# Decoder of two attention blocks and an MLP on eight cores: a new order of the steps, and another division of copies and subtractions

**Trace summary.** How to read it: one execution, slowest core, us unless ns; L and a number is a source line. 1 busy time by engine, 2 the same in 40 slices (tenths; PEclk the granted TensorE clock), 3 DMA queues, 4 the chain that set the end, 5 groups by cost and what they waited for, 6 DMA issues and landing times. The chain is left out here.

```text
span 420.7 us, 8839 instructions; the slowest of 8 cores (415.4 to 420.7 us)
## 1 busy us (share of the span) xinstructions
PE 404.1 (96%) x3142; PEld 358.4 (85%) x3142; DVE 269.1 (64%) x692; ACT 243.5 (58%) x636; POOL 130.2 (31%) x155
## 2 busy tenths in 40 slices
PE   7999999999999999799999999999979999999994
PEld 6998988898789888688998898797858798999983
DVE  1775667576686666758899869897984435351126
ACT  3656766434664635667779676877858463322240
POOL 3236360202220422012163024308493488050000
PEclk9999999999999999989999999999989999999998
DMA  7923463172061355915573747275842460000101
GB/s 217 312 74 102 139 214 100 52 199 79 27 190 38 100 133 139 246 39 149 150 204 110 212 104 183 75 192 186 223 130 62 125 239 5 0 2 0 51 0 51
DMA packets 23260, 51.04 MB, mean 121 GB/s; under 512 B 3568, under 2 KB 8880, under 8 KB 23216
## 3 DMA queue, kind: packets, MB, share of 16 engines
q1 hardware_dynamic: 23216, 50.47, 42.1%
HBM read 36.72 MB, written 1.15 MB: 90 GB/s over the span
## 5 line engine op out<-in xcount | busy, mean ns | idle before, releaser
L995 ACT ACTIVATE probs<-scores,small 128x256 f32<-128x256 f32 x192 | 95.1, 505 | 61.7 <-DVE small L1203 41.3
L300 PE MATMUL job<-region,ring 128*128 128x256 f32 x960 | 125.2, 285 | 1.6 <-DVE ring L1063 1.6
L1066 POOL TENSOR_TENSOR ring<-stage,ring 128x1024 fp32r<-128x1024 f32 x28 | 67.8, 2426 | 177.5 <-ACT ring L939 177.2
L300 PEld LDWEIGHTS job<-region,ring 128*128 128x128 f32 x960 | 118.5, 191 | 3.7 <-DVE ring L1063 1.8
L864 PE MATMUL probsT<-narrow,probs 128*128 128x128 f32 x384 | 56.8, 277 | 0.4 <-ACT pT L1003 0.4
L1211 DVE CUSTOM_DVE_ANT_0 scores<-scores,mask_add 128x256 f32<-128x256 f32 x128 | 51.5, 443 | 6.0 <-PE scores L853 5.5
L300 PE MATMUL job<-ring,region 128*128 128x256 f32 x384 | 51.7, 286 | 0.0
L864 PEld LDWEIGHTS probsT<-narrow,probs 128*128 128x128 f32 x384 | 44.6, 142 | 4.8 <-issue 1.6
L300 PEld LDWEIGHTS job<-ring,region 128*128 128x128 f32 x384 | 47.7, 191 | 0.2
L939 ACT ACTIVATE ring<-stage 128x1024 fp32r<-128x1024 f32 (+1 forms) x39 | 40.6, 1041 | 2.6 <-PE job L300 2.4
L300 PE MATMUL job<-ring,oT_hi 128*128 128x512 f32 x128 | 41.1, 402 | 0.9 <-issue 0.9
(11 more groups left out here) (119 smaller groups left out, 537.8 us busy)
## 6 DMA issues: line engine op xcount, KB each, us to landing
stage<-in_w SPq DMA_DIRECT2D x47, 512.0 KB, 4.0
pack<-nat SPq DMA_DIRECT2D x96, 128.0 KB, 2.4
rows_sb<-in_rows SPq DMA_DIRECT2D x3, 768.0 KB, 7.2
stage<-in_acts SPq DMA_DIRECT2D x4, 512.0 KB, 4.1
inv_rep<-bounce SPq DMA_DIRECT2D x16, 128.0 KB, 4.2
inv_rep<-bounce SPq DMA_DIRECT2D x32, 64.0 KB, 2.2
rows_sb<-in_acts SPq DMA_DIRECT2D x2, 512.0 KB, 11.3
x<-in_x SPq DMA_DIRECT2D x2, 512.0 KB, 12.0
```

What stands on the lines that cost most here:

```text
L300: mm = pe.matmul(out, lhs[a], rhs[b], start=first and n == 0, stop=last and n == 2)
L995: act.activation(probs[:, g % 3, t, :], scores_ps[g % 2][:, t * S:(t + 1) * S], ACT.Exp, bias=neg_max[:, g % 2, t:t + 1], scale=rstd[:, b, ...
L1066: ins = eng.tensor_tensor(lo[:, rest], raw[:, rest], hi[:, rest], ALU.subtract)
```

**Starting point.**

| | before |
|---|---|
| time, median of 3 (us) | 422.06 (422.02 to 426.08) |
| profiled execution, its own time (us) | 422.5 |
| its span on the slowest core (us) | 420.7 |
| spans of the eight cores (us) | 415.4 to 420.7 |
| TensorE busy (us, share) | 404.1, 96% |
| TensorE busy in the stretch from 280 to 320 us, and its clock | 36.19 of 40 us, 0.96 |
| VectorE busy | 269.1, 64% |
| ScalarE busy | 243.5, 58% |
| GpSimd busy | 130.2, 31% |
| granted TensorE clock, mean | 0.988 |

**Computes.**

```python
# x, ctx: (16, 256, 512); per core b = 2, so 2 x 256 rows of 512
def L0(x, ctx):                      # 16 heads of 64
    n = x * rsqrt(mean(x * x) + 1e-6) * norm_w
    q, k, v = heads(n @ wq), heads(ctx @ wk), heads(ctx @ wv)
    return x + merge(softmax(q @ k.T) @ v) @ wo
def mha(a, c, mask):                 # 16 heads of 32, with biases
    s = where(mask == 0, -1e9, (q @ k.T) / sqrt(32))
    return merge(softmax(s) @ v) @ wo + bo
def L1(x, ctx):
    x = layernorm(x + mha(x, x, tgt_mask))      # "sa"
    x = layernorm(x + mha(x, ctx, src_mask))    # "ca"
    return layernorm(x + relu(x @ w1 + b1) @ w2 + b2)   # 512 -> 2048 -> 512
out = L1(L0(x, ctx), ctx)
```

**Patch.** Only the string PLAN is changed. Every step of it stands in the new string once, as before, but nearly all of them are at other places. Twelve pieces go from `+` to `*` (cT0, k2, k4, k5, q5, q6, wo1, wo4, w1.5, w2.5, w2.6, w2.7) and seven from `*` to `+` (cT2.0, k6, q4, v2, v5, v6, v7), so VectorE subtracts 22 pieces instead of 17. Of the 96 copies of a transposed P, VectorE makes 36 instead of 46 and ScalarE 60 instead of 50. `PT_DVE`, `DVE_LO`, the job numbers and the order of loads are worked out from the string.

```diff
@@ PLAN (the steps named here; the others are laid anew in the same manner) @@
-+cT0 k0a *k0 f0 *q0 *xT0 k0b *v0 f1 sumsq0 f2 q0a q0b v0a *xT1 v0b f3 *cT1 e0
-s0
-s1 q1a e1 q1b rms0 sumsq1 k1a k1b
-s2 +k1 t0
-s3 t1 e2 v1a v1b p0.0 r0 rms1 e3 +v1
+*cT0 k0a *k0 *q0 f0 *xT0 k0b *v0 sumsq0 f1 q0a f2 q0b v0a rms0 *xT1 v0b
+s0 f3 *cT1
+s1 e0 q1a sumsq1 q1b u0 k1a e1 +k1 k1b
+s2
+s3 e2 u1 rms1 v1a v1b e3 p0.0 r0
...
-s27 m5 e26 t25 e27 k7a k7b q7a out5 q7b u26 e28 v7a rep5
-s28 +v4
-s29 v7b wo5.0 e29 wo5.1 r6 +q5 p6.0 sa0.0 sa0.1 u27 e30 u28 e31
-s30
-s31 nv6 rep6 q8a q8b t29 r7 k8a mask.sa0 k8b +k5 m6 u30 v8a p6.1 p7.0 out6 u31 v8b wo6.0
-s32 wo6.1
-s33 nv7 rep7 *v5 p7.1
+s27 q7a e26 t25 m5 out5 rep5 +q4 q7b e27 k7a k7b wo5.0 u26 r6 *q5
+s28
+s29 v7a e28 v7b wo5.1 e29 +v4 p6.0 sa0.0 sa0.1 e30 e31
+s30 t27
+s31 nv6 t28 mask.sa0 rep6 k8a k8b q8a q8b t29 v8a *k5 t30 m6 t31 out6 r7 p6.1 p7.0 v8b
+s32 wo6.0 e32 wo6.1 nv7 p7.1 rep7
+s33 +v5 *wo4 e33 e34
...
-s82 +wo7 e81 +w2.0 u80 q15b e82
-s83 m13 +w2.1 p13.1 e83 wo12.1 k15a
-s84 res.ca1 out13 k15b u81 e84 wo13.0 t82
-s85 e85
-s86 wo13.1 t83 ln2.stats
-s87 e86 t84 ln2.center r14 ln2.rsqrt t85 v15a
-s88 v15b
-s89 nv14 rep14 e87 +w1.1 ln2.scale e88 t86 e89 t87 +w1.2 p14.0 u88
-s90 ffn0.0 e90
-s91 res.ffn0 ffn0.1 u89 p14.1 +w2.2
+s82 rep13 +wo7 q15a e80 e81
+s83 +w1.1 e82 +w2.0 t80 m13 q15b
+s84 p13.1 e83 out13 k15a k15b e84
+s85 t81 e85 t82 wo13.0
+s86 wo13.1 e86 t83 ln2.stats
+s87 ln2.center v15a t84 t85
+s88 ln2.rsqrt e87 r14 v15b nv14 +w2.1
+s89 rep14 ln2.scale res.ca1 e88 t86 +w1.3 u87 p14.0
+s90 e89 t88 ffn0.0 ffn0.1
+s91 e90 p14.1 u89 +w1.2 e91 t90 e92
...
-s92 e91 e92 u90 h0a
-s93 t91 m14 out14 h0b u92 p15.0
-s94 wo14.0 e93 t93 +w2.7 e94 h1a e95 +w1.3
-s95 h1b h2a u94 h2b r15
-y0 nv15 t95 wo14.1 rep15 *w2.4 +w2.3 m15 +w1.4 p15.1 out15
-y1 h3a +w1.6 h3b
-y2 wo15.0 +w1.5 +w1.7 wo15.1 h4a +w2.5 h4b +w2.6
-y3 ln3.stats ln3.center h5a ln3.rsqrt h5b
-y4
-y5 h6a h6b h7a ln3.scale h7b
-y6 ffn1.0 ffn1.1
-y7 h8a ln4.stats h8b ln4.center h9a h9b h10a h10b
-y8
-y9 h11a ln4.rsqrt h11b ln4.scale h12a h12b
-y10 h13a
-y11 h13b h14a h14b
-y12 h15a h15b ln5.stats
-y15 res.ffn1
+s92 h0a
+s93 t91 m14 out14 h0b e93 t92 +w2.2 p15.0 e94
+s94 wo14.0 h1a
+s95 h1b r15 e95 res.ffn0 u93 h2a h2b nv15 u94 rep15
+y0 *w2.7 wo14.1 t95
+y1 h3a +w1.6 +w1.4 h3b
+y2 m15 +w2.3 p15.1 out15 *w1.5 h4a h4b wo15.0
+y3 *w2.4 +w1.7 wo15.1 h5a ln3.stats h5b ln3.center h6a *w2.6 ln3.rsqrt ln3.scale *w2.5 h6b h7a
+y4 h7b
+y5 ffn1.0
+y6 ffn1.1
+y7 h8a h8b h9a h9b ln4.stats
+y8 res.ffn1 ln4.center h10a ln4.rsqrt h10b h11a h11b h12a
+y9 h12b
+y10
+y11 h13a h13b h14a h14b
+y12 h15a ln4.scale h15b ln5.stats
+y15
```

More of the change, by code:

```diff
@@ L119 @@
-s32 wo6.1
-s33 nv7 rep7 *v5 p7.1
[L121 to L160, removed]
-s74 q14a
[L162 to L168, removed]
-s82 +wo7 e81 +w2.0 u80 q15b e82
-s83 m13 +w2.1 p13.1 e83 wo12.1 k15a
-s84 res.ca1 out13 k15b u81 e84 wo13.0 t82
-s85 e85
-s86 wo13.1 t83 ln2.stats
-s87 e86 t84 ln2.center r14 ln2.rsqrt t85 v15a
@@ L191 @@
-y8
-y9 h11a ln4.rsqrt h11b ln4.scale h12a h12b
-y10 h13a
-y11 h13b h14a h14b
-y12 h15a h15b ln5.stats
+*cT0 k0a *k0 *q0 f0 *xT0 k0b *v0 sumsq0 f1 q0a f2 q0b v0a rms0 *xT1 v0b
[3 more added lines that the diff above has]
+s3 e2 u1 rms1 v1a v1b e3 p0.0 r0
+s4 t2 nv0 k2a
+s5 rep0 e4 e5 u3 +q1 k2b +v1
+s6 m0 p0.1
+s7 e6 *q2 k3a k3b u4 *k2 q2a e7 q2b r1 v2a out0 v2b +wo0 u5
+s8 u6 nv1 *k3 q3a e8 q3b v3a *wo1 t7
+s9 t8 v3b +q3 p1.0 e9 p1.1
+s10
+s11 e10 wo0.0 rep1 +v2 e11 q4a q4b u9 k4a e12
@@ new lines @@
+s12 u10 m1
+s13 k4b t11 e13 t12 e14 r2 p2.0 p2.1
+s14 nv2 wo0.1
+s15 rep2 q5a e15 q5b t13 v4a r3 v4b t14
+s16 t15 out1 nv3 e16 e17 k5a
+s17 k5b +v3 t16 wo1.0 m2
+s18 e18 k6a k6b
+s19 wo1.1 out2 r4 p3.0 p3.1 v5a
+s20 v5b rep3 wo2.0 nv4 e19 u17 u18 +cT2.0
+s21 wo2.1 e20 m3 t19 e21 q6a q6b rep4 out3 t20 e22 +wo2
+s22 p4.0 e23 m4
+s23 p4.1 wo3.0 r5 t21 u22 wo3.1 nv5
+s24 *k4 out4 +wo3 e24 v6a
+s25 v6b u23 wo4.0 e25 u24 p5.0 p5.1
+s26 wo4.1
+s27 q7a e26 t25 m5 out5 rep5 +q4 q7b e27 k7a k7b wo5.0 u26 r6 *q5
@@ new lines @@
+s28
[4 more added lines that the diff above has]
+s33 +v5 *wo4 e33 e34
+s34 k9a u32 k9b
+s35 t33 q9a u34 e35 m7 q9b out7 e36 v9a e37
+s36
+s37 v9b wo7.0 e38
+s38 u35
+s39 res.sa0 t36 e39 wo7.1 t37
+s40 r8 t38 e40 p8.0 nv8
+s41 sa1.0 sa1.1 rep8 t39 e41
+s42 t40 e42 q10a
+s43 p8.1 e43 m8 +wo5 q10b k10a out8
+s44 k10b
+s45 e44 t41 wo8.0
+s46 e45 t42 e46 u43 wo8.1
@@ new lines @@
+s47 t44 t45 p9.0 r9 e47 mask.sa1
+s48 t46 u47 nv9 v10a
+s49 e48 v10b res.sa1
+s50 rep9 +k6 e49 *q6 p9.1 +v6 e50 u48
+s51 m9 k11a k11b e51 q11a
+s52 out9 q11b t49 u50
+s53 wo9.0 wo9.1 e52
+s54 +q7 ln0.stats e53 t51 t52
+s55 ln0.center v11a u53 e54 e55
+s56 t54 v11b ln0.rsqrt
+s57 k12a ln0.scale e56 r10 k12b
+s58 p10.0 e57 nv10 t55 e58 u56
+s59 rep10 ca0.0 u57 ca0.1 p10.1
+s60 +v7 e59 *k7 t58 e60 q12a
+s61 m10 q12b out10 v12a e61 t59 v12b e62
+s62 u60 res.ca0
+s63 e63 wo10.0 t61 r11 wo10.1 mask.ca0 p11.0
@@ new lines @@
+s64 nv11 +wo6 u62 u63 e64 rep11 k13a
+s65 t64
+s66 e65 k13b q13a e66
+s67 m11 p11.1 q13b u65 out11 v13a v13b
+s68 e67
+s69 +cT2.1 e68 wo11.0 wo11.1 ln1.stats t66 e69 t67
+s70 e70 k14a
+s71 ln1.center e71 ln1.rsqrt t68 t69 p12.0
+s72 r12 e72 ln1.scale k14b nv12 t70 t71 rep12
+s73 t72 ca1.0 ca1.1 p12.1 +w1.0 e73
+s74 q14a
+s75 u73 u74 e74 e75
+s76 m12 q14b
+s77 e76 out12 t75 v14a e77 t76 e78 e79
+s78 v14b
+s79 mask.ca1 wo12.0
+s80 t77 p13.0 r13 u78 nv13 u79
+s81 wo12.1
+s82 rep13 +wo7 q15a e80 e81
```

**Predicted.** The prediction took TensorE to bound the kernel, busy 404.1 of 420.7 us. Its terms, -0.5 (ffn0.0), +1.5 (s32) and -1.5 us (small waits and clock), were summed to about -0.5 us, giving 421.5 us, range 417 to 426.5.

**After the run.** Run time stayed within half a per cent, up by 0.43%.

The new plan takes 425.18 us (median of 20 runs) where the old one takes 423.21 us beside it. The ratio is 1.0043, with a 95% interval of 1.0029 to 1.0058: it is slower by 1.8 us, more than the measurement is uncertain. In two of the 20 runs (466.5 and 445.0 us) cores ran at a much lower granted clock; such runs are left out of every ratio and of the 1.8 us (without them the median is 425.03 us). A single run's scatter is large, so most of what follows is read from all eight cores of each trace. The experiments ran on other chips, each beside the plan before, whose median there was 421.9 to 423.1 us; only ratios and differences are compared.

What follows compares the result with a forecast made beforehand.

Steps and rivals of the forecast that it cites:

- TensorE bounds the kernel, and only its idle time can change: Whole kernel: TensorE busy 404.1 of 420.7 us; only 16.6 us of idling and time lost to lower clock can move.
- The wait for the third norm, ahead of ffn0.0, gives 0 to 1 us back: Layer norm ahead of the transposes ffn0.0: of a 2.9 us wait, 0 to 1 us comes back, summed as -0.5 us.
- the two reasons given: Between wo13.1 and ffn0.0: wo13.1 comes one score closer to wo13.0, and VectorE copies one P^T less behind it.
- The 1.7 us wait for the packing of q and k is that of s32, which loses 2.4 us of cover: 1.5 us lost: First self-attention score: wo6.0 moves behind s32, cover shrinks 2.4 us, the wait may grow as much; summed as +1.5 us.
- Small waits and clock give 1.5 us, as VectorE and GpSimd are relieved: Start and busy middle: small waits shrink by 1 to 2 us, clock included; summed as -1.5 us.
- The relief: Off the path: VectorE subtractions add 5.6 us, ten copies of 0.68 us go; GpSimd is freed of 5 x 2.4 us.
- ffn1.0 still just fits behind the norm: Last part: ffn1.0 comes about 14 us of matmuls behind wo15.1 instead of 22; the norm took 10.2 us plus 0.7.
- The other side of no change, 427 us, by the covers ahead of s32 and ffn1.0: Both shorter covers open whole, each followed by low clock: 427 us; slower by over 1% was given 0.21.

**Why the prediction was wrong.**

The prediction was 421.5 us, 0.6 us less than before, with 417 to 426.5 us as its range. The kernel became 1.8 us slower, 425.18 us: inside the range, but it moved the other way.

The main cause of the loss is one wait of TensorE, 1.04 us on all eight cores, ahead of y5 (one of the MLP's second products), for the low part of the weight piece w2.5. The new plan has VectorE subtract it behind ln3.scale, for which VectorE stands idle 2.1 us until GpSimd has the reciprocal root. The new end alone, put into the old plan, made that kernel 1.1 us slower on the mean and the slowest core, ratio 1.0024 (1.0004 to 1.0044). With the subtraction moved ahead of ln3.rsqrt the wait was gone on all eight cores and the end took 83.43 instead of 84.70 us; the ratio went from 1.0043 to 1.0025, which by the times alone is within their uncertainty.

Beside it the new order of the self-attention goes with more uneven cores. All six kernels that had it showed a standard deviation of 2.0 to 2.5 us between the eight spans, the others 1.5 to 2.1 us. With the old order of the self-attention and of the second layer norm put back, besides w2.5's subtraction, the slowest core was 2.0 us above the mean core instead of 3.5 us. The ratio was then 0.9949 (0.9928 to 0.9970), but in that comparison the kernel before ran at a lower granted clock (0.989 against 0.993), which can make up for more than the gain of the mean core. How the order makes the cores uneven was only read from the trace: some cores get their replicated sums later, and the same cores wait at two output projections. It is open.

Point by point:

- **TensorE bounds the kernel, and only its idle time can change.** Held. It is busy 405.2 us after and 404.1 us before; in the profiled execution the mean core's span rose by 2.2 us, 1.2 us of it idle time of TensorE. The other 1.0 us is matmuls spaced wider, such as those behind a wait (y5 took 2.98 us instead of 2.72 us); it was not accounted for singly. It isn't the clock: up to the last matmul the lower clock cost 1.7 us a core before and 1.6 us after.
- **The wait for the third norm, ahead of ffn0.0, gives 0 to 1 us back.** The size held, in part by luck. The stretch around the third norm takes 0.9 us less (58.90 to 58.04 us), but 0.6 us of it is that four cores instead of seven fell to a lower clock at the wait. The wait fell from 2.9 to 2.25 us, and nv14 got a new one of 0.65 us. One of the two reasons given was misread: between wo13.1 and ffn0.0 VectorE copies one P^T in either plan (u88 before, u87 after), not one less.
- **The 1.7 us wait for the packing of q and k is that of s32, which loses 2.4 us of cover: 1.5 us lost.** This step failed, and erred to the other side. The waits for packing stood at s34, s40 and s50. They went altogether, 1.4 us on the mean core, and s32 waits 0.2 us: 1.2 us gained where 1.5 us was to be lost. The summary of waits names a line and a releaser, not a step; the place was guessed where one look at the time of the wait would have told it (176 us, at s40, on the profiled core).
- **Small waits and clock give 1.5 us, as VectorE and GpSimd are relieved.** This is the step that turned the sign. All that is not ffn0.0 or packing cost the mean core 4.3 us: 1.2 us in the end, 1.3 us in waits at wo7.0 and wo9.0, 0.6 us around the second layer norm, 0.9 us at the start (0.5 us over the traces of all nine kernels), and 0.3 us not placed. The relief was smaller than counted: VectorE's subtractions took 7.5 us more, not 5.6 us (the 1.12 us was the mean of a group that mixes whole pieces of 1.23 us with halves of 0.69 us), so with 6.8 us of copies less it was in all busy 1.0 us longer, and GpSimd 8.7 us less, not 12 us. Nor was room what y5 lacked: VectorE stood idle for 2.1 us ahead of w2.5's subtraction, held by its place in the queue. The terms were also thought of as means, and the metric is the slowest of eight cores.
- **ffn1.0 still just fits behind the norm.** True of ffn1.0, and the wrong question. With 14 us of matmuls behind wo15.1 it waited for nothing. The miss stands one step ahead, at y5: the sum priced w2.5's subtraction as 1.1 us on an engine with room, and didn't ask what stood in front of it in that engine's queue.
- **The other side of no change, 427 us, by the covers ahead of s32 and ffn1.0.** The kernel came out on that side, but by another way: s32 waited 0.2 us and ffn1.0 not at all. The tail behind the last matmul was unchanged, as predicted (6.0 us in both).

The prediction priced the dealing (which engine makes which copies and subtractions) as some small waits less, apart from the order. The two can't be priced apart: the new order with the old dealing takes 432.5 us, ratio 1.0276, with y5 waiting 4.45 us for GpSimd. The dealing is what lets this order run.

**What to carry to other kernels.**

When work goes to another engine, price its place in that engine's queue, not its length: look for an instruction ahead of it that waits for a third engine, and for who needs the result before that one. Where the metric is the slowest of several cores, a wait that depends on when a DMA lands can cost more than its mean; read it for every core, and see whether the same cores wait again. Before a ratio under 1% is credited to a change, compare the granted clocks of the two sides: here 0.989 against 0.993 was worth more than the gain. A piece of a well fitted order can't be put into another order for a test without looking at the seam: three of the five kernels that were put together from both plans got waits of 0.8 to 4.6 us, on every core, that neither whole plan has.

**What the runs showed of the hardware.**

VectorE and GpSimd held each other up. GpSimd's small steps took 0.65, 0.56 and 1.05 us beside VectorE's norm and subtraction, which read two tensors from SBUF, and 0.20 us else. In the other direction, the two VectorE instructions that scale the third norm, on which ffn0.0 waits, took 3.5 us beside a GpSimd subtraction in the new kernel (and as much on core 1 before):

```profile
301.33 3.51 DVE L1321 SCALAR_TENSOR_TENSOR x<-x,small,rows_sb 128x512 f32<-128x512 f32 x2 [0.39 <-POOLq L1104]
```
```profile
301.49 2.81 POOL L1066 TENSOR_TENSOR ring<-stage,ring 128x1024 fp32r<-128x1024 f32 x1 [0.24 <-POOL small L315]
```

The same pair takes 1.41 us alone (ln3.scale, above). The Trainium skill, "SBUF — State Buffer", section "Who interferes with whom", says that a VectorE instruction with two SBUF inputs contends with a GpSimd instruction that reads SBUF, and that issue order decides which of them is held. The traces agree: 1.41 us became 3.51 us on one side, 0.20 us became 1.05 us on the other. In the two lines above both sides lost, as GpSimd's subtraction took 2.81 instead of 2.40 us. It wasn't tried to take that GpSimd subtraction out of the way of ln2.scale; 2.1 us of the 2.25 us that ffn0.0 still waits may lie there, which is open.

A step behind a P V step, whose outputs are 32 or 64 wide, took longer than behind any other, on all eight cores: a half projection 1.62 us instead of 1.44 us, a score of a 32-wide head 0.43 us instead of 0.24 us, the transposes of a P 0.59 us instead of 0.44 us. A score of a 64-wide head took the same 0.91 us. Both plans have 26 places where another step follows a P V step, so it nearly cancels here.

A stretch at half the granted clock (0.5) cost a core 1.7 us. It began within 1.5 us of the end of the wait ahead of ffn0.0. It came on 14 of 16 cores in the two traces where that wait was 2.9 us, and on 31 of 56 in the seven where it was 2.25 us.
